# One more layer-norm chunk in the first update stage, one fewer in the tail, of a graph-network kernel

## What was changed

The constants of the schedule: the first update stage takes eight chunks in place of seven, and two chunks in place of three are left for the tail. The rest follows from them: `LEARLY` goes from 27 to 28, `OPEN_BLOCKS` from 40 to 30. The tail of before is batches of 4, 6 and 8 blocks, chunk, 10 blocks, chunk, 10 blocks, chunk, 10 blocks, 10 blocks; that of after is batches of 4, 6, 10 and 8 blocks, chunk, 10 blocks, chunk, 10 blocks, 10 blocks.

```diff
 LROUND = (None, 3, 3, 7)
-LSTAGE = (None, 7, 7)
-LAFTER = 3
+LSTAGE = (None, 8, 7)
+LAFTER = 2
 LEARLY = LCH - LAFTER
 CHUNK_AT = list(range(LAFTER, LCH)) + list(range(LAFTER - 1, -1, -1))
```

## The computation

```python
def _edge_conv(x, src, dst, edge_attr, W, b, denom):
    msg = jnp.concatenate([x[src], edge_attr], axis=1) @ W + b
    s = jax.ops.segment_sum(msg, dst, num_segments=x.shape[0])
    return s / denom[:, None]
...
outputs = [_edge_conv(x, src, dst, edge_attr, W0, b0, denom)]
for W, b in ((W1, b1), (W2, b2), (W3, b3)):
    cat = jnp.concatenate(outputs, axis=1)
    outputs.append(_edge_conv(cat, src, dst, edge_attr, W, b, denom))
x = _layernorm(x + outputs[-1], axis=-1)
...
```

## The kernel as it stood

| quantity | before |
|---|---|
| median of 3 runs | 943.06 us (940.01 to 943.32) |
| profiled execution: its time, its span | 947.58 us, 945.8 us |
| VectorE busy | 722.9 us (76%) |
| GpSimd busy | 679.0 us (72%) |
| ScalarE busy | 516.7 us (55%) |
| TensorE busy | 455.7 us (48%) |
| HBM over the span | 252 GB/s |

### One profiled run, no edit

One profiled execution on the slowest core, in us unless ns is written; L12 is line 12 of the kernel. 1 busy time (PEld: TensorE's weight loads), 2 busy tenths in 40 slices (PEclk: granted clock), 3 DMA queues, 4 the chain that ended last, 5 costly groups with the idle time before them and its releaser, 6 DMA issues.

```text
span 945.8 us, 13759 instructions
## 1 busy us (share of the span) xinstructions
PE 455.7 (48%) x2922; PEld 346.9 (37%) x2946; DVE 722.9 (76%) x2603; ACT 516.7 (55%) x1351; POOL 679.0 (72%) x652
## 2 busy tenths in 40 slices
PE   3455564776677798996784530025200565600000
PEld 1345553554445465663452530025200465600000
DVE  6887898877777896667867879579777799879920
ACT  7676774756656565665653333574264644405640
POOL 6676777777773667776765778877787777777663
PEclk9565765656666899998997675557555677755555
DMA  6799995999960566764555987999799998833220
GB/s 169 215 294 290 294 305 147 256 311 312 310 188 24 178 199 213 258 228 144 179 180 185 321 283 179 286 296 360 219 252 314 335 348 271 280 103 120 80 82 28
DMA packets 216935, 213.64 MB, mean 226 GB/s; under 512 B 18770, under 2 KB 198859, under 8 KB 216815
## 3 DMA queue, kind: packets, MB, share of 16 engines
q1 hardware_dynamic: 186159, 142.20, 48.7%
q0 software_dynamic: 26336, 44.55, 17.8%
q10 hardware_dynamic: 4320, 25.56, 6.6%
HBM read 116.83 MB, written 121.34 MB: 252 GB/s over the span
## 4 chain that ended last, share of the span: by engine, by line
DVE 44%; SPq 15%; DMA 12%; issue 10%; PE 8%; ACT 5%; POOL 3%; DVEq 2%; ACTq 0%; POOLq 0%
SPq L541 9%; DVE AC L1818 6%; DMA area<-x_and_z_of_nodes 6%; DVE area L1194 4%; SPq L522 4%; DVE area L1816 3%; DMA out_rows<-area 3%; ACT area L979 2%; POOL out_rows L813 2%; PE hp L2188 2%; DMA AC<-src_low_rows 2%; SPq L536 2%; DVE UT L1860 2%; DVE UT L1930 2%; PE segp L2188 2%
## 5 line engine op out<-in xcount | busy, mean ns | idle before, releaser
L712 POOL DMA_INDIRECT G<-x_in,srci x196 | 209.1, 1067 | 78.7 <-issue 55.1
L722 POOL DMA_INDIRECT x_and_z_of_nodes<-area,sum_rows x140 | 140.6, 1005 | 70.0 <-ACT area L950 40.6
L979 ACT ACTIVATE area<-area,AC 128x128 f32<-128x128 f32 x299 | 117.5, 480 | 41.8 <-DVE AC L1826 41.7
L2331 PE MATMUL segp<-ZERO 128*128 128x390 f16 (+1 forms) x34 | 16.3, 480 | 176.0 <-DVE EC L1846 157.6
L917 ACT ACTIVATE UT<-segp,UT 128x1 f32 x168 | 43.9, 261 | 87.0 <-PE segp L2084 62.9
L754 POOL DMA_INDIRECT G<-part_rows,s0r x70 | 71.7, 1024 | 22.6 <-issue 19.2
L950 ACT ACTIVATE area<-hp,zero,inv 128x512 f32<-128x512 f32 x72 | 54.5, 777 | 59.4 <-PE hp L2188 33.7
L2084 PE MATMUL segp<-SX,G 128*128 128x128 f32 x336 | 78.7, 422 | 4.9 <-ACT SX L893 3.3
L813 POOL DMA_INDIRECT out_rows<-UT,idx x58 | 57.4, 990 | 26.1 <-issue 16.8
L2084 PEld LDWEIGHTS segp<-SX,G 128*128 128x128 f32 x336 | 72.2, 322 | 5.6 <-ACT SX L893 3.6
L745 POOL DMA_INDIRECT UT<-x_and_z_of_nodes,idx x58 | 59.4, 1025 | 17.7 <-issue 17.4
(11 more groups left out here) (487 smaller groups left out, 1534.6 us busy)
## 6 DMA issues: line engine op xcount, KB each, us to landing
part_rows<-area SPq DMA_DIRECT2D x36, 768.0 KB
area<-x_and_z_of_nodes SPq DMA_DIRECT2D x30, 832.0 KB, 8.5
x_and_z_of_nodes<-ZERO SPq DMA_DIRECT2D x24, 1024.0 KB
x_and_z_of_nodes<-x_in SPq DMA_DIRECT2D x24, 1024.0 KB
area<-x_in SPq DMA_DIRECT2D x23, 832.0 KB, 7.9
out_rows<-area ACTq DMA_DIRECT2D x23, 832.0 KB, 5.6
LATE<-x_in SPq DMA_DIRECT2D x7, 832.0 KB
out_rows<-LATE ACTq DMA_DIRECT2D x7, 832.0 KB, 6.5
```

Of the source, the lines that this page charges most:

```text
L712: g.indirect_dma_start(G[:, slot, 0:D], None, x, bass.IndirectOffsetOnAxis(ap=srci[:, c:c + 1].bitcast(u32), axis=0), bounds_check=last_no ...
L722: g.indirect_dma_start(XZ2, bass.IndirectOffsetOnAxis(ap=sum_rows[:, c:c + 1], axis=0), HS3[:, q % 2, j, 3 * D:4 * D], None, bounds_check= ...
L979: last = a.activation(XLS[b][:, k], XLS[b][:, k], ACT.Identity, bias=shift[:, b, r:r + 1], scale=rs[:, b, r:r + 1])
```

## Timing with the edit

Run time stayed within half a per cent, up by 0.39%.

| quantity | before | after |
|---|---|---|
| median of 22 runs each | 942.74 us (935.56 to 950.93) | 945.60 us (941.52 to 951.82) |
| ratio to before | | 1.0039, 95% interval 1.0022 to 1.0057 |
| profiled execution: its time, its span | 947.58 us, 945.8 us | 947.58 us, 945.8 us |

The kernel is 0.39% slower, 3.7 us of 942.7 by the ratio (interval 2.1 to 5.4), and the interval of the ratio does not contain 1. The two profiled executions happen to end alike, because the one of before was 4.8 us above its own median and that of after 2.0 above its; single executions of one kernel lie several microseconds apart. The traces are therefore used for where time goes, and the timed ratios for how much.

The account below looks back on a forecast made before the run. VectorE's chunk work was taken to set round 2's start and the tail's last batches, with GpSimd pacing the second update: 943.1 + 10.5 - 6.2 = 947.4 us. Prediction 947.2 us, range 940.5 to 951.5.

Parts of the forecast that it names:

- The sign: Whole kernel: a small loss expected; chances 0.12 faster, 0.46 within half a per cent, 0.42 slower.
- the first: First update stage: the eighth chunk makes round 2 start about one chunk period later, 10.5 us.
- the second: Round 2 to tail: the delay passes to the second update, which GpSimd paces, and through round 3 to the tail.
- the third: Tail: stores wait for normalized blocks; with one chunk fewer on VectorE the last batches come 6.2 us sooner.
- The way to a gain that the prediction named: First update stage: early loads fill the 5.16 us ScalarE wait; cost some 3 us, tail gives 6 to 8, about 939 us.

Follow-up runs that it names:

- the stage half: Kernel before with an eighth, repeated chunk in the first update stage, three chunks kept in the tail, 31 chunks of work: 948.04 us, ratio 1.0079.
- the tail half alone: Kernel before with two chunks in the tail, seven in the first update stage, top chunk left out, 29 chunks of work: 937.36 us, ratio 0.9939.

## Afterwards

### Why the prediction was right in its sum, and where it was wrong

**The main cause.** The moved chunk delays GpSimd's chain of stores, which ends the changed kernel, by about as much as that chain had spent waiting, and by somewhat more: its first store came 8.0 us later in the pair of traces and 9.0 us later by the means over five traces, and the chain from first to last store became 7.9 us shorter. With a repeated chunk added to the first update stage alone (31 chunks) the kernel took 0.79% more (0.53 to 1.04), 7.4 us; with one chunk left out of the tail alone (29 chunks) it took 0.61% less (0.33 to 0.89), 5.7 us. These two intervals overlap; that the exchange loses is shown by the whole change, which measured +0.39% (0.22 to 0.57), 3.7 us.

**The forecast** was 947.2 us, a small loss of 10.5 us in the stage less 6.2 us in the tail. Measured were 945.60 us (946.4 by the ratio on 942.74). The sign was right, and the forecast loss of 4.3 us lies within the measured interval of 2.1 to 5.4. Of the steps, the first was oversized, the second failed for one of two engines, and the third named the wrong engine for the end after the change.

**The cost in the stage.** The prediction priced the eighth chunk at 10.5 us, by two chunk starts 10.2 us apart (no row shows the other 0.3). That was one of six spacings in the stage before, which lie between 5.8 and 13.6 us and are 8.4 us in the mean. In the changed kernel round 2's first chunk came 9.1 us later than before (643.47 against 634.39). It is made, but for 0.1 us, of 4.0 us of waiting for its loads and 6.2 us on VectorE, less 1.0 us by which the chunk before it ended sooner in that execution. A run of the stage half whose extra chunk moved almost no bytes cost 3.8 us in place of 7.4, and delayed round 2, counted from the start of the stage and by the means, by 6.3 us in place of 9.7. So the larger part of the delay in the stage is the engines' work and the rest comes with the transfers; of the cost in time the runs give the shares only roughly. It was said that the wait for ScalarE at the start of round 2 would stand behind the eighth chunk too: it was 5.16 us before and 5.37 us after, since ScalarE scales the chunk ahead (5.11 us) before it takes the next square root, whichever chunk is last. The way to a gain that the prediction named, early loads that let the chunk fill that wait, did not come about: the loads were waited for until 629.88 us, and the wait for ScalarE stood behind them.

The loads came late for two reasons. One is the order of the program: the x rows go into a ring of four buffers, so SyncE can issue a chunk's loads only when the store of the chunk four before it has landed. In the changed kernel that store was issued by ScalarE at 615.01 us, and SyncE, which had waited 11.8 us for it, issued the eighth chunk's loads at 621.85 and 622.23 (timeline of the issuing queues):

```profile
615.01 0.34 ACTq L982 DMA_DIRECT2D out_rows<-area  x1
...
621.85 0.33 SPq L649 DMA_DIRECT2D area<-x_in  x1
622.23 0.53 SPq L652 DMA_DIRECT2D area<-x_and_z_of_nodes  x1
```

The other is the crowd on the DMA engines. From the issue of the store to that of the load it took 6.8 us, and from the issue of the z load to the chunk's start 7.6 us; in the tail of the kernel before, where the DMA engines' mean busy share was 0.30 (839 to 912 us), a chunk's store landed in 3.7 to 3.9 us and its z rows in 5.8. In the stage that share was 0.88 between 566 and 633 us before, and 0.91 between 566 and 643 us after. How much of the 4.0 us each reason makes was not tested. The Trainium skill's page "Trainium Kernel Development and Optimization" (Key Constraints) says that transfers issued from the SP, ACT and POOL queues run on the same 16 DMA engines and interleave. The trace agrees, as in this stage the chunks' loads (SyncE's queue) go beside GpSimd's scatters and ScalarE's stores at a share of 0.91.

**The delay on its way to the tail.** The prediction let the whole delay arrive. Through round 2 it passed whole: GpSimd, which had no wait over 0.45 us there before, now waited 4.79, 4.17 and 1.88 us for TensorE to free its gather buffers, and its first scatter of the second update stage came 9.1 us later (685.83 against 676.69). On GpSimd it nearly arrived: the tail's first store came 8.0 us later. On VectorE it did not: the first statistics of the tail came 4.4 us later in the same pair, and 5.5 against GpSimd's 9.0 us by the means over five traces. Part of that is an idle time of VectorE at the start of the tail. Before, on its timeline:

```profile
834.03 0.27 DVE L2009 TENSOR_TENSOR nh<-UT,SX 128x64 f32<-128x64 f32 x1 [2.65 <-issue]
836.94 0.61 DVE L1930 SCALAR_TENSOR_TENSOR UT<-UT,nh 128x128 f32<-128x128 f32 x2 [2.64 <-issue]
...
839.06 0.87 DVE L1938 BATCH_NORM_STATS2 area<-UT 128x6 f32<-128x128 f32 x4
```

After the change:

```profile
840.64 0.27 DVE L2009 TENSOR_TENSOR nh<-UT,SX 128x64 f32<-128x64 f32 x1 [2.33 <-issue]
841.36 0.61 DVE L1930 SCALAR_TENSOR_TENSOR UT<-UT,nh 128x128 f32<-128x128 f32 x2 [0.45 <-DVE nh L2009]
...
843.46 0.87 DVE L1938 BATCH_NORM_STATS2 area<-UT 128x6 f32<-128x128 f32 x4
```

The second idle time, in which nothing that the profile shows was waited for in the kernel before, shrank from 2.64 to 0.45 us, and the first by 0.3 us. The rest, 1.1 us, was lost before the tail: VectorE's last addition of round 3 came 6.9 us later (837.90 against 830.97), while GpSimd's last gather of that round's sums came 8.0 us later (828.62 against 820.58).

**The gain in the tail.** The prediction took VectorE's 6.2 us per chunk as the gain, since the stores waited for normalized blocks before. That holds for the tail half alone: 5.7 us, with a wait of 1.03 us left before the last 20 stores. In the whole change it is no longer VectorE that ends the tail. GpSimd starts 8.0 us later, VectorE's batches come in time, and the 58 stores run without a wait, most of them 1.29 us apart. One more chunk taken out of that tail changed nothing (+0.32% in place of +0.39%). So the chain from GpSimd's first store to its last shortened by 7.9 us in the traces, from 82.25 to 74.38 us, in place of 6.2. The prediction had put stores without any gap at about 8 us, but did not use that in its sum. It can hardly shorten further by work taken from VectorE: 57 steps of 1.29 us are 73.5 us, and with the one chunk more taken out it was 73.79.

**Why the sum came out.** In part by luck. By the traces the stage cost less than forecast (9.0 us at GpSimd's first store, in place of 10.5), and the tail gave more (7.9 in place of 6.2). These two errors do not offset each other: both make the forecast loss too large, and the traces alone would put the net at 0.1 us (this pair) to 1.1 us (first store 9.0 us later by the means, chain 7.9 us shorter). The timed runs put it at 3.7 (2.1 to 5.4), nearer to the forecast than to what the traces show of its parts. The profiled execution of before is part of the reason: it was 4.8 us above its median, that of the changed kernel 2.0 us above its, and the difference is that between the two medians, 2.9 us. About half of that, 1.5 us, is seen in the first update stage, whose seven chunks took 64.37 us to the first chunk of round 2 in this execution and 62.85 us in the kernel with the tail half alone, which has the same stage. Where the other half lies is not shown.

**What stays open.** Why VectorE's idle time at the start of the tail is 2.64 us in the kernel before and 2.41 us with the tail half alone, and 0.45 us in all four kernels with eight chunks in the stage, was not tested. The Trainium skill's page "Runtime: NRT & Kernel Launch" (Instruction fetch mechanics) says that instructions are fetched in blocks of 256, and that a taken branch to outside the two blocks held waits for a fetch. The place would fit: a conditional block starts there, and the eighth chunk moves what follows it in the instruction stream. No run here shows the fetch itself. It is also open where the part of the timed loss arises that the traces do not have.

### What to carry to other kernels

An earlier stage that has idle time does not take work moved from a tail for nothing: look at what ends the idle time. Here it was the loads of the very kind of work that was added, which wait for a buffer and so for an earlier chunk's store, and a wait for ScalarE that follows whichever chunk is last.

A tail with a producer and a consumer has two starts and two rates; a delay must be followed to each. When the consumer (here 58 stores of 1.29 us) is freed of its last wait, its own chain from its first issue is the floor: here one more chunk of 6.2 us taken from the producer gave nothing.

### What was not expected of the hardware

VectorE stood idle 2.3 to 5.5 us at several places where a round or stage begins, for nothing that the profile shows (5.31 us ahead of the second update stage before, 5.04 us after); one of these, of 2.4 to 2.6 us, came and went with the number of chunks in the first update stage, as told above.
